# Four layers on eight cores: where the expert weights are split, a native fp32 down product, and one scan for the decay

**Profile.** The page is one execution under the profiler, slowest core; times in us unless marked ns, Lnnn a source line. Parts: engine busy times, 40 slices in busy tenths (PEclk is TensorE's granted clock), DMA queues, the critical chain, the costliest instruction groups (busy, mean ns, idle before and its releaser), DMA issues. The chain is left out here.

```text
span 234.7 us, 4204 instructions; the slowest of 8 cores (229.5 to 234.7 us)
## 1 busy us (share of the span) xinstructions
PE 199.0 (85%) x1206; PEld 153.7 (65%) x1206; DVE 190.6 (81%) x489; ACT 160.1 (68%) x459; POOL 154.3 (66%) x177
## 2 busy tenths in 40 slices
PE   7469995997979988999996979989379999959590
PEld 5235764895769877998985756678256668828270
DVE  1586779799999999999989534669937989999985
ACT  3345697387678977999896437569649776657560
POOL 7512145369999999999896413229829779597902
PEclk9955897699799999999999979999859999999978
DMA  6997803200031001300000032000000399900011
GB/s 136 291 330 213 326 16 89 48 0 1 14 91 35 3 0 35 87 16 4 0 0 4 0 84 52 1 3 0 0 0 0 51 222 220 217 21 0 0 38 54
DMA packets 8884, 15.86 MB, mean 68 GB/s; under 512 B 1722, under 2 KB 5662, under 8 KB 8126
## 3 DMA queue, kind: packets, MB, share of 16 engines
q1 hardware_dynamic: 8464, 15.47, 25.0%
q10 hardware_dynamic: 398, 0.12, 0.2%
HBM read 12.64 MB, written 0.59 MB: 56 GB/s over the span
## 5 line engine op out<-in xcount | busy, mean ns | idle before, releaser
L1271 POOL TENSOR_TENSOR relu_sq<-relu 128x512 f32<-128x512 f32 x22 | 26.2, 1198 | 12.9 <-ACT relu L1222 10.8
L1233 ACT ACTIVATE hid_hi<-hid 128x512 fp32r<-128x512 f32 x32 | 20.2, 630 | 14.5 <-DVE hid L1388 12.0
L386 PE MATMUL bank<-squares,k_sq 128*128 128x128 f32 x128 | 19.3, 297 | 8.5 <-DVE k_sq L643 8.5
L1278 POOL TENSOR_TENSOR hid_lo<-hid,hid_hi 128x512 fp32r<-128x512 f32 x15 | 22.2, 1477 | 4.5 <-DVE hid L1388 2.7
L386 PEld LDWEIGHTS bank<-squares,k_sq 128*128 128x128 f32 x128 | 16.6, 202 | 9.6 <-DVE k_sq L643 7.2
L401 PEld LDWEIGHTS bank<-x_tok 128*128 128x128 f32 x128 | 16.7, 192 | 8.2 <-issue 6.5
L1222 ACT ACTIVATE relu<-bank 128x512 f32<-128x512 f32 x36 | 20.8, 590 | 1.5 <-PE bank L1121 1.3
L500 ACT ACTIVATE x_tok<-bank,rstd 128x128 f32<-128x128 f32 x64 | 18.2, 372 | 4.7 <-POOL rstd L757 4.6
L763 POOL TENSOR_TENSOR diff<-x_ch_sb 128x512 f32<-128x512 f32 x16 | 18.8, 1176 | 3.4 <-ACT x_ch_sb L506 3.4
L131 POOL TENSOR_TENSOR norm_rstd<-norm_var_eps,norm_power 128x4 f32<-128x4 f32 x16 | 19.7, 1233 | 2.0
L146 ACT ACTIVATE x_tok<-z,norm_rstd 128x128 f32<-128x128 f32 x56 | 17.8, 397 | 3.5 <-POOL norm_rstd L131 3.4
(11 more groups left out here) (224 smaller groups left out, 580.6 us busy)
## 6 DMA issues: line engine op xcount, KB each, us to landing
weights_wide<-combine_rows SPq DMA_DIRECT2D x8, 512.0 KB, 14.3
x_ch<-in_xT SPq DMA_DIRECT2D x3, 1024.0 KB, 12.8
h_stacked<-h_hi SPq DMA_DIRECT2D x24, 64.0 KB, 2.0
up_raw<-in_up SPq DMA_DIRECT2D x1, 1152.0 KB, 17.5
dn_raw<-in_dn SPq DMA_DIRECT2D x1, 1152.0 KB, 19.7
x_ch<-in_xT SPq DMA_DIRECT2D x2, 512.0 KB, 6.5
h_stacked<-h_lo SPq DMA_DIRECT2D x12, 64.0 KB, 2.0
expert_select_raw<-in_select SPq DMA_DIRECT2D x1, 768.0 KB, 5.7
```

The source lines that it names most:

```text
L386: last = e.matmul(VP[:, k * P:(k + 1) * P], k2[p][:, k * P:(k + 1) * P], sq("W_v"), start=True, stop=True)
L1233: e.activation(hh[g % NR][:, :], src[:, :], ACT.Copy).then_inc(s_hh, 1)
L1271: e.tensor_tensor(h2[g % NH][:, :], r[g % NR][:, :], r[g % NR][:, :], ALU.mult).then_inc(s_h2, 1)
L1278: e.tensor_tensor(hl[g % NR][:, :], src[:, :], hh[g % NR][:, :].bitcast(F32), ALU.subtract).then_inc(s_hlp, 1)
```

**Timings so far.**

- median of 3 runs: 236.2 us (235.1 to 236.51)
- the profiled execution: 236.61 us, span 234.7 us
- busy share of the span: PE 85%, DVE 81%, ACT 68%, POOL 66%
- 60 to 90 us (layer 1, steady): PE 27.45, DVE 28.80, ACT 24.33, POOL 28.95 of 30 us; granted clock 0.96
- 90 to 120 us (layer 1, steady): PE 29.14, DVE 27.64, ACT 27.00, POOL 28.17 of 30 us; granted clock 1.00
- 160 to 170 us (up products, router): PE 6.43, DVE 9.52, ACT 8.16, POOL 9.26 of 10 us
- 200 to 210 us (blocks of the second chunk): PE 7.94, DVE 9.85, ACT 5.93, POOL 7.57 of 10 us
- 210 to 220 us (the same): PE 8.16, DVE 9.93, ACT 6.51, POOL 8.65 of 10 us

**Computes.**

```python
# 1: a scan over time, 32 states per batch
delta = softplus(x @ Wdelta + bdelta)
A_log_cum = clip(cumsum(-softplus(A) * delta), -20, 20)
B_shift = delta * (x @ Wb + bb) * exp(-shifted(A_log_cum))
h = exp(A_log_cum) * cumsum(B_shift)
x = norm(x + h @ Wc + bc + x @ Wd + bd)
# 2: r, k, v product with the previous token
x = norm(x + sigmoid(xr @ W_r.T) * (relu(xk @ W_k.T) ** 2 @ W_v.T))
# 3: q, k, v with batch statistics over ALL tokens, per-head product, then
x = norm(x + out @ Wp.T + bp)
# 4: 32 experts of 64 units, 6 chosen by a router, and a shared part of 256 units
h = relu(x @ up.T) ** 2 * combine
x = norm(x + h @ down.T + shared)
```

**Patch.**

- The decay's cumulative sum is one scan on delta with a minimum at 20 / decay; the factor moves into the scale of the two exponentials. The multiplication before the scan and the clipping after it are gone.
- The up weights are split in layer 2, in 8 slices of 288 columns, high part on ScalarE, low part on GpSimd. The down weights are not split.
- The down product is one native fp32 product of the hidden block with the down weights; the hidden block is not split.
- The late matrices (Wq, Wk, Wv, Wp) are centred at the end of layer 1; the normed x2 of the own chunks is written straight into its resident tile, and bp is added by four one-row products for each chunk in the attention's output bank.
- LEAD goes from 12 to 24 blocks and LAG from 6 to 3, TAPER from 8 to 2.

```diff
-        def piece(j):
-            kind, at = ("up", "dn")[j // (NJ // 2)], j % (NJ // 2) * JW
-            flat = lambda ap: ap.rearrange("p a b -> p (a b)")[:, at:at + JW]
-            return kind, flat(raw[kind][:, :, :]), flat(m[kind + "_hi"][:, :, :]), flat(m[kind + "_lo"][:, :, :])
+        def normed(c):
+            return m["tok"][:, c * TT:(c + 1) * TT, :] if c < OCH else x2k[c % 2]
...
-                left_by_delta(GP)
-                e.wait_ge(late_ready, 9)
+                e.wait_ge(s_k2, NCH)
+                e.wait_ge(late_ready, 6)
                 for b in range(3):
-                    last = e.transpose(GP[:, b * P:(b + 1) * P], m["wrows"][:, b, :], sq("ident"))
+                    last = e.transpose(KP[:, b * P:(b + 1) * P], m["wrows"][:, b, :], sq("ident"))
                 last.then_inc(weights_turned, 1)
 
             def gram(c, p):
                 if c == 0:
-                    e.wait_ge(late_ready, 10)
+                    left_by_delta(GP)
...
-                need(e, gram_mm, c - 1)
-                need(e, x2_turned, min(c - 1, OCH))
-                need(e, kept, min(c - 1, OCH))
-                n2.apply(e, c, p, x2k[p], z[c % 3])
+                if c >= OCH + 2:
+                    e.wait_ge(gram_mm, c - 1)
+                n2.apply(e, c, p, normed(c), z[c % 3])
...
+            def copy_weights(_):
+                e.wait_ge(weights_turned, 1)
+                e.activation(m["wct"][:, :, :], KP[:, 0:3 * P].rearrange("p (b c) -> p b c", b=3), ACT.Copy).then_inc(late_ready, 1)
...
-                e.tensor_scalar(alog[:, at], delta[:, u, at], acol[:, 3:4], None, ALU.mult).then_inc(s_alog, 1)
-                e.wait_ge(s_alog, i + 1)
-                need(e, s_clip, i)
+                need(e, s_en, i)
+                need(e, s_ep, i)
                 for g in groups:
-                    e.tensor_tensor_scan(cum[:, g * T:(g + 1) * T], ones[:, :], alog[:, g * T:(g + 1) * T], 0.0,
-                                         ALU.mult, ALU.add).then_inc(s_cum, 2 // len(groups))
+                    e.tensor_tensor_scan(dsum[:, g, 1:T + 1], delta[:, u, g * T:(g + 1) * T], bound.broadcast_to([P, T]), 0.0,
+                                         ALU.add, ALU.min).then_inc(s_dsum, 2 // len(groups))
...
-                e.wait_ge(s_cum, 2 * i + 2)
-                need(e, s_en, i)
-                need(e, s_ep, i)
-                e.tensor_scalar(clip[:, groups[0]:groups[-1] + 1, 1:T + 1], gv(cum[:, at]), -20.0, 20.0,
-                                ALU.max, ALU.min).then_inc(s_clip, 1)
...
-            def split_hi(j):
-                kind, src, hi, _ = piece(j)
-                e.wait_ge(w_in[kind], 16)
-                e.tensor_copy(hi, src).then_inc(w_hi, 1)
+            def center_bp(_):
+                e.wait_ge(rows_in, 16 * 4)
+                e.tensor_reduce(mean_p[0:1, 0:1], m["bp"][:, :], AX.X, ALU.add).then_inc(bp_ready, 1)
+                e.wait_ge(bp_ready, 1)
+                e.tensor_scalar(mean_p[0:1, 0:1], mean_p[0:1, 0:1], 1.0 / D, None, ALU.mult).then_inc(bp_ready, 1)
+                e.wait_ge(bp_ready, 2)
+                e.tensor_scalar(m["bp_cen"][:, :], m["bp"][:, :], mean_p[0:1, 0:1], None, ALU.subtract).then_inc(bp_ready, 1)
 
             def center_late(_):
 
-                e.wait_ge(sq_in, 16)
-                e.wait_ge(rows_in, 16 * 4)
-                for at, src in ((slice(0, 1), sq("Wp")), (slice(1, 2), m["bp"][:, :]), (slice(2, 5), m["wrows"][:, :, :])):
+                for at, src in ((slice(1, 4), m["wrows"][:, :, :]), (slice(4, 5), sq("Wp"))):
                     e.tensor_reduce(mean_p[:, at], src, AX.X, ALU.add).then_inc(late_ready, 1)
+                e.wait_ge(late_ready, 2)
+                e.tensor_scalar(mean_p[:, 1:5], mean_p[:, 1:5], 1.0 / D, None, ALU.mult).then_inc(late_ready, 1)
                 e.wait_ge(late_ready, 3)
-                e.tensor_scalar(mean_p[:, :], mean_p[:, :], 1.0 / D, None, ALU.mult).then_inc(late_ready, 1)
-                e.wait_ge(late_ready, 4)
-                for i, (src, dst) in enumerate([(sq("Wp"), m["wp"][:, :]), (m["bp"][:, :], m["bp_cen"][:, :])]
-                                               + [(m["wrows"][:, b, :], m["wrows"][:, b, :]) for b in range(3)]):
-                    e.tensor_scalar(dst, src, mean_p[:, i:i + 1], None, ALU.subtract).then_inc(late_ready, 1)
-            def copy_weights(_):
-                e.wait_ge(weights_turned, 1)
-                e.tensor_copy(m["wct"][:, :, :], GP[:, 0:3 * P].rearrange("p (b c) -> p b c", b=3)).then_inc(late_ready, 1)
...
-                (("scan", 5), decay_sums), (3, square_k), (("part", 0, 6), copy_weights), (2, mix), (4, stats2),
+                (("scan", 4), decay_b), (("part", 2, 3), h_low), (("part", 0, 5), center_bp),
+                (("scan", 5), decay_sums), (3, square_k), (2, mix), (4, stats2), (("part", 0, 20), center_late),
                 (("part", 2, 0), shifted_early), (("later", 2), h_low), (("part", 2, 2), state_early),
-                (("part", 4, 2), soft_sum), (3, gate), (("part", 3, 1), soft_sum), (("job", 2), split_hi),
+                (("part", 4, 2), soft_sum), (3, gate), (("part", 3, 1), soft_sum),
...
-            def keep(c, p):
-                if c >= OCH:
-                    return
-                e.wait_ge(late_ready, 6)
-                e.wait_ge(n2.normed, TT * (c + 1))
-                e.tensor_tensor(m["tok"][:, c * TT:(c + 1) * TT, :], x2k[p][:, :, 0:D],
-                                m["bp_cen"][:, :].rearrange("p (k c) -> p k c", k=1).broadcast_to([P, TT, D]), ALU.add).then_inc(kept, 1)
-            def split_lo(j):
-                _, src, hi, lo = piece(j)
-                e.wait_ge(w_hi, j + 1)
-                e.tensor_tensor(lo, src, hi.bitcast(F32), ALU.subtract).then_inc(w_lo, 1)
...
-        LEAD, LAG = 12, 6
+        LEAD, LAG = 24, 3
         TURN = 4
         NH = LEAD + 3
         r, h = ([sb(f"{n}{k}", [P, CH]) for k in range(NR)] for n in ("relu", "hid"))
         h2 = [sb(f"relu_sq{k}", [P, CH]) for k in range(NH)]
-        hh, hl = ([sb(f"{n}{k}", [P, CH], F32R) for k in range(NR)] for n in ("hid_hi", "hid_lo"))
-        oT, x4 = each("out_ch"), each("x4_tok", (P, TT, D))
+        oT = [m["x2T"][:, c * CH:(c + 1) * CH] for c in range(OCH)]
+        x4 = [m["up_raw"][:, TT * c:TT * (c + 1), :] for c in range(OCH)]
...
+        NW, HI_EARLY, LO_EARLY = 8, 5, 2
+        WW = NB * P // NW
+        w_hi, w_lo = sem("weights_hi"), sem("weights_lo")
+        cut = lambda n, j: m[n][:, :, :].rearrange("p a b -> p (a b)")[:, j * WW:(j + 1) * WW]
...
-        TAPER, SLOW, LEAST = 8, 2, 3
-        EDGE, LAST = 7, 4
+        TAPER, SLOW, LEAST = 2, 2, 3
...
-                e.wait_ge(s_mp, c + 1)
                 e.wait_ge(s_qk, c + 1)
                 for k in range(TT):
-                    last = e.matmul(OP[c][:, k * P:(k + 1) * P], qk[c][:, k * P:(k + 1) * P], mp[c][:, k // 2, :], start=True, stop=True)
+                    e.matmul(OP[c][:, k * P:(k + 1) * P], m["ones"][:, :], m["bp_cen"][:, :], start=(k == 0), stop=False,
+                             skip_group_check=True)
+                e.wait_ge(s_mp, c + 1)
+                for k in range(TT):
+                    last = e.matmul(OP[c][:, k * P:(k + 1) * P], qk[c][:, k * P:(k + 1) * P], mp[c][:, k // 2, :], start=False,
+                                    stop=(k == TT - 1), skip_group_check=True)
...
+                if c == 0:
+                    e.wait_ge(w_lo, (j * P + P - 1) // WW + 1)
...
-                e.wait_ge(s_hh, g + 1)
-                e.matmul(O[c][:, :], m["dn_hi"][:, j, :], hh[g % NR][:, :], start=(g % NB == 0), stop=False, skip_group_check=True)
-                e.matmul(O[c][:, :], m["dn_lo"][:, j, :], hh[g % NR][:, :], start=False, stop=False, skip_group_check=True)
-                low_done(e, g)
-                e.matmul(O[c][:, :], m["dn_hi"][:, j, :], hl[g % NR][:, :], start=False, stop=(g in (NB - 1, NB2 - SB - 1)),
+                src = hidden(e, g)
+                e.matmul(O[c][:, :], m["dn"][:, j, :], src[:, :], start=(g % NB == 0), stop=(g in (NB - 1, NB2 - SB - 1)),
                          skip_group_check=True).then_inc(d_mm, 1)
...
+                    for b in range(SB):
+                        down(b)
...
+            def weights_high(j):
+                e.activation(cut("up_hi", j), cut("up_raw", j), ACT.Copy).then_inc(w_hi, 1)
+            for j in range(HI_EARLY):
+                weights_high(j)
...
-            def high(g):
-                src = hidden(e, g)
-                need(e, d_mm, g - NR + 1)
-                e.activation(hh[g % NR][:, :], src[:, :], ACT.Copy).then_inc(s_hh, 1)
...
+            def weights_low(j):
+                e.wait_ge(w_hi, j + 1)
+                e.tensor_tensor(cut("up_lo", j), cut("up_raw", j), cut("up_hi", j).bitcast(F32), ALU.subtract).then_inc(w_lo, 1)
             e.memset(power[:, :], -0.5).then_inc(power_set, 1)
+            for j in range(LO_EARLY):
```

(119 more changed lines are left out.)

34 lines of the change are left out of this document (12 added, 22 removed).

**After the run.** The kernel now needs 3.9% less time.

The changed kernel takes 227.41 us (median of 4 executions, 226.27 to 227.95) against 236.35 us for the kernel before in the same comparison. The ratio is 0.961, with a 95% interval of 0.958 to 0.964: 3.9% faster, some 9 us.

What follows compares the result with a forecast made beforehand. The prediction took VectorE as sublayer 4's limit before and TensorE after, with VectorE and GpSimd 92 to 96% busy in layer 1. It summed 236.2 - 7.5 - 4 + 1.8 = 226.5 us, range 221 to 232.

Steps and rivals of the forecast that it cites:

- The forecast total: Whole kernel: 226.5 us expected, between 221 and 232; faster by over 1% given 0.91.
- -7.5 us for sublayer 4: Sublayer 4: TensorE becomes the limit instead of VectorE; last down product ends near 220 instead of 227.7 us.
- -4 for layer 1: Layer 1: less VectorE and GpSimd work removes half of TensorE's 8.5 us wait for the squared k, 4 us less.
- +1.8 for sublayer 3 and the centring ahead of it: Attention's one-row products, about 1.3 us showing, and centring with transposes before the last gram, 0.5 us: 1.8 us added.
- ReLU and squares hold the 26 early up products to about 0.8 us each: Start of sublayer 4: ReLU and squares pace the early up products, which adds 3 us.
- TensorE itself is 92 to 97% busy from 60 to 120 us, so I count half of that wait: Layer 1: TensorE's busy share lets only half of its 8.5 us wait for the squared k count, 4 us less.
- The 0.5 us that the forecast charged for centring at the end of layer 1: Drain of layer 1: late centring, with the transposes ahead of the last gram, costs 0.5 us.
- The splits on ScalarE and GpSimd fit into idle time: Weight splits moved to layer 2: they fit into idle time before and between the sigmoids; no cost was counted.
- The four one-row products, priced at 1.3 us: Attention chunks: four one-row products each, on the chain there, of which about 1.3 us shows.
- The strongest other way: Sublayer 4: fp32 down products run at 1.2 GHz for half the blocks, giving 242 us; slower was given 0.03.

**Why the prediction was right, and where it was not.**

**The measured outcome.** The kernel takes 227.4 instead of 236.35 us, 3.9% less, because two stages gave 15.6 us and one took 7.5 back. In sublayer 4 VectorE no longer sets the pace: without the split of the hidden block TensorE is busy 10 of 10 us from 200 to 210 us (before, 7.9 of 10), and the stage takes 65.4 instead of 72.7 us. With the native down product and its unsplit hidden block alone, added to the kernel before, the stage already took 67.95 us. Layer 1 ends at 126.0 instead of 134.3 us: VectorE and GpSimd do less there, and less of it ahead of the squares of k for which TensorE waits. In between, contention with the work moved to GpSimd made sublayer 3 take 26.4 instead of 19.0 us.

**The forecast total held by luck.** 226.5 us was predicted, 227.4 measured. The terms were -7.5 us for sublayer 4, -4 for layer 1 and +1.8 for sublayer 3 and the centring ahead of it; the stages show -7.3, -8.3 and +7.5. Only the first is near. The two errors, of 4.3 and 5.7 us, nearly cancelled.

**Sublayer 4, -7.5 predicted, -7.3 measured.** The mechanism was right: drop VectorE's low parts, pay TensorE 0.86 us for a down product instead of 0.72, and TensorE becomes the limit. One step under it was wrong: "ReLU and squares hold the 26 early up products to about 0.8 us each". They did take about 0.8 us each on the slowest core, but the cause was the clock. The first products started 0.43 us apart instead of 0.235. In the changed kernel the first four took 1.3 to 1.4 us each, the others 0.70. With GpSimd's cast moved away and the clock full, the 26 up products and two down products were done in 20.0 us, which is 0.70 us for each up product (two down products take 1.72). The lead of 24 blocks, which the forecast took along, is worth nothing measurable in this kernel: with a lead of 12 it took 227.4 us. Whether it would be worth something once the first up products run at the full clock was not tried.

**Layer 1, -4 predicted, -8.3 measured.** The step that failed is "TensorE itself is 92 to 97% busy from 60 to 120 us, so I count half of that wait". It read a late stretch and carried it over the stage. From the ninth to the sixteenth chunk, where TensorE is indeed the limit, the change brings only 0.5 us (34.97 instead of 35.47 us between squared ks). The gain lies before: 3.4 us at the first squared k and 4.9 us between the first and the ninth (medians of the cores, so the three do not add up exactly to 8.3). There a busy TensorE was no proof of a limit either: from 30 to 60 us its clock was 0.87 to 0.94 on the eight cores before, and is 0.94 to 1.00 now.

By undoing one part each: centring the late matrices early again, with their transposes and copy, made layer 1 end 3.1 us later, putting both weight splits back 2.0 us, the decay in three steps 1.3 us. These figures carry an error of about a microsecond, as layer 1 ended anywhere from 125.4 to 127.0 us in three executions in which it was the same. The 87.8 us from the first to the sixteenth squared k became 82.4, and that length repeats within 0.2 us wherever layer 1 is unchanged: of its 5.4 us the splits carry 2.2 and the decay steps 0.5. With the early centring that length is 81.3 us on three cores and 83.6 to 84.9 on five. What is left over, with GpSimd's addition of the bias to x2 for the own chunks in it, was not tried by itself. The 0.5 us that the forecast charged for centring at the end of layer 1 did not come: from the last squared k to the gram matrix it is 8.74 us with the centring there and without it.

**Sublayer 3, +1.8 predicted, +7.5 measured.** The step that failed is "The splits on ScalarE and GpSimd fit into idle time", which put their cost at nothing. They fitted into GpSimd's idle time and not into VectorE's: the two engines get in each other's way. Steps of VectorE on the chain that take 0.16 us alone took 0.7 us beside the low parts, and a norm step of 0.48 us took 2.09 us beside a 1.88 us cast. The change had moved that cast behind the norm's roots, a move that the forecast did not count: in the kernel before it stood 5.8 us ahead of them. TensorE waited 2.3 and 2.1 us in the stage, and products behind both waits ran in part at 1.2 GHz: sixteen 128-column ones took 3.15 instead of 2.05 us, and the mean clock from 150 to 160 us is 0.66 on the slowest core. Moving only the cast to an earlier place made the kernel 223.2 us, 4.2 us less; with both splits back in layer 1 the stage took 23.9 instead of 26.4 us. The four one-row products, priced at 1.3 us, take 1.1 us from start to start for each of the two chunks and lie on the chain in full, 2.2 us; that is read from the trace (below) and was not undone. The cast's 2.2 us in this stage, the splits' 2.6 and these 2.2 make 7.0 of the 7.5 us.

```profile
140.04 1.15 PE L1074 MATMUL bank<-bp_cen_row,ones_row 1*128 1x128 f32 x8
141.12 1.16 PE L1078 MATMUL bank<-weights_wide 128*128 128x128 f32 x8
142.21 1.15 PE L1074 MATMUL bank<-bp_cen_row,ones_row 1*128 1x128 f32 x8
143.30 1.16 PE L1078 MATMUL bank<-weights_wide 128*128 128x128 f32 x8
```

The Trainium skill, "GPSIMD Engine Reference", section Specifications, states that GpSimd's SBUF interfaces are shared with VectorE, with contention for VectorE instructions that have two SBUF inputs or run in a two-port mode. The three small steps have two SBUF inputs, and their 0.16 to 0.7 us agree; the norm step reads one SBUF tensor, and no run here shows which mode it ran in.

**The strongest other way**, that half of the down products run at the 1.2 GHz level, did not come: the clock is 1.00 from 160 to 220 us on the slowest core. The loss of clock that did come lay ahead of them.

**What to carry to other kernels.**

Price work that is moved to an idle engine by what it does to its neighbour's short steps on the chain, not by whether it fits the idle time; with VectorE and GpSimd, look at which steps of the one stand beside which of the other. Where TensorE waits, removing 1.6 us of a wait gave 4.2 us here, as the products behind it had run at half speed: put a helper engine's free work before that stretch, not in it. And read the limit of a long stage in several places, with the granted clock beside the busy share, before one stretch's limit is taken for all.

**What the runs showed of the hardware.**

- A scan on VectorE is held by GpSimd as other steps are, whatever its operations. Two scans of 256 elements took 1.27 us or 2.06 us in either form: with add and minimum and one broadcast column as the second operand, 1.27 us at 19.9 us and 2.06 us at 33.3 us of the changed kernel's core 1; with multiply and add and a row of ones, 1.27 us at 36.4 us and 2.07 us at 62.0 us of core 1 before. Beside the long ones GpSimd's 128x512 difference of 1.1 to 1.2 us was running. The bounded scan took the place of three steps of 2.2 us (0.50, 1.27 and 0.42, from 20 to 23 us on core 1 before), so it saves VectorE 0.1 to 0.9 us in each unit of 512.
- A step of 3 columns on VectorE can be held about as long as a slice of 288 columns on GpSimd: 0.16 us became 0.68 to 0.72 us beside slices of 0.76 us.
- A wait of 2.07 us of TensorE, in a stretch where it had also waited before, was followed by a mean clock of 0.66 to 0.83 from 150 to 160 us on all eight cores (on core 6 2.71 instead of 1.93 us for the logits, and four up products of 1.3 to 1.4 us). With the wait at 0.47 us the clock stayed at 1.00 on seven cores; on core 6 some ten of its products still ran at half speed. And with the splits back in layer 1 one core waited 1.85 us and kept 1.00 behind it. So the wait makes the drop likely and does not alone decide it; what does is not shown.
